# The last stage written out, with x and U split into high and low parts and one block-diagonal rotation per pair

### Which function is being tuned?

```python
U, _ = jnp.linalg.qr(P)                      # P: 288 x 64
R = _rotation(cond, W, b)                    # 64 x 64 for each sequence, expm of a skew matrix
z = jnp.einsum('btn,nd->btd', x, U)
z_rot = jnp.einsum('btd,bde->bte', z, R)
x_rot = x + jnp.einsum('btd,nd->btn', z_rot - z, U)
```

### What does the change do?

`rotate` is written anew. The Python loops over the groups run out in full on every engine; before, the groups between the first and the last were a hardware loop. The transposed x is split into a high part of type fp32r (a copy on ScalarE) and a low part, the rest (a subtraction on VectorE), and so are U and its transpose. The product into the subspace is then high by high, low by high and high by low: six fp32r products of 128 rows and one of 96 rows, which holds the last 32 channels three times. Before, it was three f32 products. The rotation multiplies each pair once, with z laid out block-diagonally (`z_d`, zeros elsewhere), instead of once for each sequence; its result stands twice in the 128 rows of one bank, and becomes a high half and a low half (`dz_r`). The way back is two fp32r products per pair, (high, low) by high and high by low, instead of one in f32. The copies of x for the transposes (`x_s`) go, except for the 32 last channels, written three times by GpSimd, which also doubles the rotation. There is one bank fewer for the rotation (9 jobs on 8 banks in a turn, before 10), and the last group is stored pair by pair.

```diff
--- before.py
+++ after.py
@@ -1473,81 +1473,122 @@
 
     with ExitStack() as ctx:
         m = Memory(nc, ctx)
-        xs, dz, out = [("x", t) for t in range(3)], [("dz", 0), ("dz", 1)], [("out", p) for p in range(GP)]
+        xs, out = [("x", t) for t in range(3)], [("out", p) for p in range(GP)]
         ps = m.banks("rot_ps", 8)
-        jobs = Jobs(m, "rot", ps, xs + dz + [("z",)] + out, xs + [("z",)])
+        jobs = Jobs(m, "rot", ps, xs + [("dz",), ("z",)] + out, xs + [("z",)])
         prod = m.sb("diag_prod", [P, RK])
         pivots = m.sb("pivots", [P, 1])
         sign = m.sb("sign", [RK, 1])
         scale = m.sb("scale", [RK, 1])
         t_scaled = m.sb("t_scaled", [RK, RK])
-        t_tr = m.sb("t_tr", [RK, RK])
-        u = m.sb("u", [P, 3, 2 * RK])
-        u_t = m.sb("u_t", [RK, C])
-        x_s = m.sb("x_s", [P, GP, C])
-        e_s = m.sb("e_s", [P, GP, 2, RK])
-        x_t = m.sb("x_t", [P, 3, TG])
-        z_t = m.sb("z_t", [P, TG])
-        dz_t = m.sb("dz_t", [RK, TG])
-        copied, e_copied, done, stored = m.sem("x_copied"), m.sem("e_copied"), m.sem("rot_done"), m.sem("stored")
+        t_tr = m.sb("t_tr", [RK, 2 * RK])
+        p_rest = m.sb("p_rest", [RK, 3 * CR])
+        x_rest = m.sb("x_rest", [P, 2, GP, 3 * CR])
+        e_two = m.sb("e_two", [P, 2, GP, 2 * RK])
+
+        u_hi, u_lo = m.sb("u_hi", [P, 2, 2 * RK], F32R), m.sb("u_lo", [P, 2, 2 * RK], F32R)
+        u_r = m.sb("u_r", [3 * CR, 2 * RK], F32R)
+        ut_hi, ut_lo = m.sb("ut_hi", [P, C], F32R), m.sb("ut_lo", [RK, C], F32R)
+        x_hi, x_lo = m.sb("xt_hi", [P, 2, TG], F32R), m.sb("xt_lo", [P, 2, TG], F32R)
+        x_r = m.sb("xt_rest", [3 * CR, TG], F32R)
+        z_d = m.sb("z_diag", [P, TG])
+        dz_r = m.sb("dz_parts", [P, TG], F32R)
         basis_step, pivots_done = m.sem("basis_step"), m.sem("pivots_done")
-        root_done, t_turned, u_done, u_copied = m.sem("root_done"), m.sem("t_turned"), m.sem("u_done"), m.sem("u_copied")
+        root_done, t_turned, u_done, ut_done = m.sem("root_done"), m.sem("t_turned"), m.sem("u_done"), m.sem("ut_done")
+        u_high, u_low = m.sem("u_high"), m.sem("u_low")
+        p_ready, x_ready, e_ready = m.sem("p_rest_ready"), m.sem("x_rest_ready"), m.sem("e_ready")
+        z_zeroed, x_high, dz_high, stored = m.sem("z_zeroed"), m.sem("xt_high"), m.sem("dz_high"), m.sem("stored")
         block = ctx.enter_context(nc.Block())
 
         def rows_of(t):
-            return P if t < 2 else CR
+            return P if t < 2 else 3 * CR
 
         @block.gpsimd
         def _(pool):
+            def rest_of_x(g):
+                if g > 1:
+                    jobs.wait_full(pool, g - 3, ("x", 2))
+                pool.tensor_copy(x_rest[:, g % 2].rearrange("p q (r c) -> p q r c", r=3),
+                                 st.x[:, g * GP:(g + 1) * GP, 2 * P:C].unsqueeze(2).to_broadcast([P, GP, 3, CR])
+                                 ).then_inc(x_ready, 1)
+
+            def twice_e(g):
+                if g > 1:
+                    jobs.wait_full(pool, g - 2, ("dz",))
+                pool.tensor_copy(e_two[:, g % 2].rearrange("p q (r k) -> p q r k", r=2),
+                                 st.rotation[:, g * GP:(g + 1) * GP, :].unsqueeze(2).to_broadcast([P, GP, 2, RK])
+                                 ).then_inc(e_ready, 1)
+
+            rest_of_x(0)
+            pool.tensor_copy(p_rest[:].rearrange("k (r c) -> k r c", r=3),
+                             st.p_t[:, 2 * P:C].unsqueeze(1).to_broadcast([RK, 3, CR])).then_inc(p_ready, 1)
             pool.wait_ge(pivots_done, 1)
             pool.tensor_tensor(scale[:], pivots[0:RK, :], st.minus_half[0:RK, 0:1], ALU.pow).then_inc(root_done, 1)
+            pool.memset(z_d[:], 0.0).then_inc(z_zeroed, 1)
+            pool.wait_ge(st.rotation_in, 32)
+            twice_e(0)
+            for g in range(1, GROUPS):
+                rest_of_x(g)
+                twice_e(g)
 
         @block.sync
         def _(sp):
             dst = io["out"].rearrange("(q b) l c -> (b l) q c", b=2)
-            with sp.Fori(0, GROUPS) as g:
-                sp.wait_ge(done, g + 1)
-                sp.dma_start(dst[:, bass.ds(g * GP, GP), :], st.x[:, bass.ds(g * GP, GP), :]).then_inc(stored, 16)
-            sp.wait_ge(stored, 16 * GROUPS)
+            for g in range(GROUPS - 1):
+                for p in range(GP):
+                    jobs.wait_taken(sp, g, ("out", p))
+                sp.dma_start(dst[:, g * GP:(g + 1) * GP, :], st.x[:, g * GP:(g + 1) * GP, :]).then_inc(stored, 16)
+            for p in range(GP):
+                q = (GROUPS - 1) * GP + p
+                jobs.wait_taken(sp, GROUPS - 1, ("out", p))
+                sp.dma_start(dst[:, q:q + 1, :], st.x[:, q:q + 1, :]).then_inc(stored, 16)
+            sp.wait_ge(stored, 16 * (GROUPS - 1 + GP))
 
         @block.scalar
         def _(act):
 
-            def stage_x(g):
-                act.copy(x_s[:], st.x[:, bass.ds(g * GP, GP), :]).then_inc(copied, 1)
-
-            def stage_e(g):
-                act.copy(e_s[:], st.rotation[:, bass.ds(g * GP, GP), :].unsqueeze(2).to_broadcast([P, GP, 2, RK])
-                         ).then_inc(e_copied, 1)
-
-            def take_x(at):
-                for t in (0, 2):
+            def high_x(g, at):
+                for t in range(3):
                     jobs.wait_full(act, at, ("x", t))
-                    act.copy(x_t[0:rows_of(t), t, :], jobs.bank(at, ("x", t))[0:rows_of(t), :]
-                             ).then_inc(jobs.free_of(at, ("x", t)), 1)
-
-            stage_x(0)
-            take_x(-1)
-            act.wait_ge(st.rotation_in, 32)
-            stage_e(0)
-
-            def body(g):
+                    out = x_hi[:, t, :] if t < 2 else x_r[:]
+                    act.copy(out, jobs.bank(at, ("x", t))[0:rows_of(t), :]).then_inc(x_high, 1)
+
+            def take_z(at):
+                jobs.wait_full(act, at, ("z",))
+                for b in range(2):
+                    rows = slice(RK * b, RK * (b + 1))
+                    cp = act.copy(z_d[rows, :].rearrange("k (q b l) -> k q b l", b=2, l=L)[:, :, b, :],
+                                  jobs.bank(at, ("z",))[rows, :].rearrange("k (q b l) -> k q b l", b=2, l=L)[:, :, b, :])
+                cp.then_inc(jobs.free_of(at, ("z",)), 1)
+
+            high_x(0, -1)
+            act.wait_ge(u_done, 1)
+            for t in range(3):
+                n = rows_of(t)
+                out = (u_hi[:, t, :] if t < 2 else u_r[:]).rearrange("p (w k) -> p w k", w=2)
+                act.copy(out, ps[4 + t][0:n, 0:RK].unsqueeze(1).to_broadcast([n, 2, RK])
+                         ).then_inc(u_high, 1)
+            act.wait_ge(ut_done, 1)
+            act.copy(ut_hi[:], ps[7][:, 0:C]).then_inc(u_high, 1)
+            act.wait_ge(z_zeroed, 1)
+            take_z(-1)
+            for g in range(GROUPS):
                 if not is_last(g):
-                    stage_x(g + 1)
-                    take_x(g)
-                    jobs.wait_full(act, g, ("dz", 1))
-                    stage_e(g + 1)
-            for_groups(act, body)
+                    high_x(g + 1, g)
+                jobs.wait_full(act, g, ("dz",))
+                act.copy(dz_r[:], jobs.bank(g, ("dz",))[:]).then_inc(dz_high, 1)
+                if not is_last(g):
+                    take_z(g)
 
         @block.vector
         def _(dve):
-            def take_x(at):
-                jobs.wait_full(dve, at, ("x", 1))
-                dve.tensor_copy(x_t[:, 1, :], jobs.bank(at, ("x", 1))[:]).then_inc(jobs.free_of(at, ("x", 1)), 1)
-
-            def take_z(at):
-                jobs.wait_full(dve, at, ("z",))
-                dve.tensor_copy(z_t[:], jobs.bank(at, ("z",))[:]).then_inc(jobs.free_of(at, ("z",)), 1)
+            def low_x(g, at):
+                for t in range(3):
+                    dve.wait_ge(x_high, 3 * g + t + 1)
+                    r = slice(0, P) if t < 2 else slice(2 * CR, 3 * CR)
+                    out, hi = (x_lo[:, t, :], x_hi[:, t, :]) if t < 2 else (x_r[r, :], x_r[r, :])
+                    dve.tensor_tensor(out, jobs.bank(at, ("x", t))[r, :], hi.bitcast(F32), ALU.subtract
+                                      ).then_inc(jobs.free_of(at, ("x", t)), 1)
 
             jobs.open(dve)
 
@@ -1561,100 +1602,98 @@
             dve.tensor_scalar(scale[:], sign[:], 1.0, scale[:], ALU.add, ALU.mult).then_inc(basis_step, 1)
             dve.wait_ge(basis_step, 3)
             dve.tensor_scalar(t_scaled[:], st.elim[0:RK, RK:P], scale[:], None, ALU.mult).then_inc(basis_step, 1)
-            take_x(-1)
             dve.wait_ge(t_turned, 1)
-            dve.tensor_copy(t_tr[:], ps[7][0:RK, 0:RK]).then_inc(basis_step, 1)
-
-            dve.wait_ge(u_done, 1)
+            dve.tensor_copy(t_tr[:].rearrange("k (r j) -> k r j", r=2), ps[7][0:RK, 0:RK].unsqueeze(1).to_broadcast([RK, 2, RK])
+                            ).then_inc(basis_step, 1)
+            low_x(0, -1)
+
             for t in range(3):
```

(98 more changed lines are left out.)

### What does the profiler show before the change?

How to read it: one execution, slowest core, us unless ns; L and a number is a source line. 1 busy time by engine, 2 the same in 40 slices (tenths; PEclk the granted TensorE clock), 3 DMA queues, 4 the chain that set the end, 5 groups by cost and what they waited for, 6 DMA issues and landing times. The chain is left out here.

```text
span 962.6 us, 17940 instructions
## 1 busy us (share of the span) xinstructions
PE 870.2 (90%) x5737; PEld 760.5 (79%) x5737; DVE 579.2 (60%) x1312; ACT 420.5 (44%) x959; POOL 420.9 (44%) x985
## 2 busy tenths in 40 slices
PE   5806997799999999999999998899999999997997
PEld 1406997698989898998989898798899889975554
DVE  3793645465867667584857677557645755632443
ACT  0423685445355545455344554534532543341330
POOL 1125376025453544444354445555565546563000
PEclk9855999989999999999999999999999999997997
DMA  6943001100101010000001010410110011010122
GB/s 187 299 139 44 1 0 30 39 1 1 26 1 25 0 25 0 0 25 0 25 0 25 0 25 1 70 25 0 25 25 1 24 25 25 0 26 1 49 74 74
DMA packets 35087, 32.67 MB, mean 34 GB/s; under 512 B 13896, under 2 KB 33996, under 8 KB 34994
## 3 DMA queue, kind: packets, MB, share of 16 engines
q1 hardware_dynamic: 30834, 27.59, 11.3%
q10 hardware_dynamic: 4224, 4.72, 1.4%
HBM read 25.34 MB, written 6.96 MB: 34 GB/s over the span
## 5 line engine op out<-in xcount | busy, mean ns | idle before, releaser
L704 POOL TENSOR_TENSOR root<-gram_k,powers 128x1 f32<-128x1 f32 x64 | 39.8, 622 | 244.2 <-ACT square_k L695 244.2
L1235 PE MATMUL scores<-k_t,q_diag 128*128 128x64 f32 x1024 | 120.2, 276 | 1.9 <-ACT q_diag L1042 1.9
L1235 PEld LDWEIGHTS scores<-k_t,q_diag 128*128 128x128 f32 x1024 | 118.1, 193 | 4.2 <-ACT q_diag L1042 2.8
L1064 ACT COPY prob_t<-att_ps 128x512 f32<-128x512 f32 x64 | 34.5, 589 | 150.1 <-PE att_ps L1245 150.0
L825 PE MATMUL mlp_ps<-h_parts,w_hi 128*128 128x512 f32 x288 | 91.4, 398 | 1.9 <-DVEq L758 1.9
L825 PE MATMUL att_ps<-h_parts,wqk_hi 128*128 128x512 f32 x256 | 87.7, 425 | 4.5 <-issue 4.5
L1442 PE MATMUL mlp_ps<-w_hi,g_hi 128*128 128x288 f32 x288 | 85.1, 295 | 0.0
L1444 PE MATMUL mlp_ps<-w_hi,g_lo 128*128 128x288 f32 x288 | 84.9, 295 | 0.0
L1443 PE MATMUL mlp_ps<-w_lo,g_hi 128*128 128x288 f32 x288 | 84.7, 294 | 0.0
L1399 DVE TENSOR_TENSOR g_lo<-g,g_hi 128x512 fp32r<-128x512 f32 x72 | 49.7, 713 | 46.0 <-ACT g_hi L1381 46.0
L1042 ACT COPY q_diag<-att_ps 32x512 f32<-32x512 f32 x128 | 73.8, 576 | 5.8 <-PE att_ps L825 4.6
(11 more groups left out here) (241 smaller groups left out, 2110.0 us busy)
## 6 DMA issues: line engine op xcount, KB each, us to landing
gate<-gates SPq DMA_DIRECT2D x32, 288.0 KB, 4.6
x<-in_x_dram ACTq DMA_DIRECT2D x8, 576.0 KB, 7.9
out_dram<-x SPq DMA_DIRECT2D x8, 576.0 KB, 3.0
l_room<-in_L_cond_W_dram SPq DMA_DIRECT2D x1, 2268.0 KB
ada_room<-in_L_cond_W_ada_dram SPq DMA_DIRECT2D x1, 1728.0 KB
stage<-in_L_cond_W_fc_dram SPq DMA_DIRECT2D x1, 1296.0 KB
ada_room<-in_L_cond_W_fc_dram SPq DMA_DIRECT2D x2, 576.0 KB
skew_dram<-l1t_room SPq DMA_DIRECT2D x1, 1024.0 KB, 6.8
```

The costliest lines, as they stand in the source:

```text
L704: pool.tensor_tensor(self.root[:], self.gram_k[:], st.powers[:, 0:1], ALU.pow)
L1235: mm = pe.matmul(scores[:, i, tok], q_diag[:, t % 2, i, s, :, :], k_t[:, t % 2, tok], start=True, stop=True)
```

### How fast was the old version?

| | before |
|---|---|
| median of 3 runs | 963.71 us (958.06 to 964.63) |
| span of the profiled execution | 962.6 us |
| PE (TensorE products), whole span | 870.2 us, 90% |
| DVE (VectorE), whole span | 579.2 us, 60% |
| ACT (ScalarE), whole span | 420.5 us, 44% |
| POOL (GpSimd), whole span | 420.9 us, 44% |
| mean granted TensorE clock | 0.952 |
| last stage: first transpose to the end of the span | 879.2 to 962.6 us |
| PE busy between 900 and 950 us | 49.09 of 50.00 us |
| DVE, ACT, POOL busy there | 23.11, 15.93, 0.00 us |

### What was expected?

TensorE was taken to set the pace in the last stage. Savings of 8 us in the loop, 2 at the start and 3 at the end summed to 13 us, giving 951 us, range 943 to 964 us.

### What happened to the run time?

The edit hardly moved the run time (-0.45%).

| | before | after |
|---|---|---|
| median of 20 runs | 962.84 us (957.87 to 966.88) | 957.26 us (953.72 to 962.89) |
| span of the profiled execution | 962.6 us | 956.0 us |

The ratio after to before is 0.9955, with a 95% interval of 0.9937 to 0.9973. The change makes the kernel faster by a little under half a per cent. The medians lie 5.6 us apart, the means 4.1 us.

The account below looks back on a forecast made before the run.

Parts of the forecast that it names:

- seven turns of the loop: Last stage's loop: each turn 1.15 us less, seven times, 8 us in all.
- eight products back cost about 1.05 us: Way back in a loop turn: eight products at the MLP's 0.125 us each, about 1.05 us.
- The forecast turn: Last stage's loop: 5.2 + 0.9 + 1.3, about 7.4 us a turn, against 8.56 before.
- The product into the subspace waits for the third low part: Loop turn: the third low part comes about 3.5 us after the transposes begin; TensorE is ready at 2.6.
- The seven products into the subspace: Loop turn: seven products of 512 columns take about 1.6 us.
- The wait for the fourth addition: Loop turn's end: the fourth addition ends about 1.2 us after the last product back; 1.3 us enters the turn.
- The additions: VectorE in a loop turn: four additions, 0.47 us each, beside four subtractions, 4.8 us a turn together.
- The start: Last stage's start: no staging copy and a shorter first entry, against more copies of the basis; 2 us less.
- The end: Last stage's end, clock at 0.55: shorter products and a smaller last store give 3 us.
- The way to the other side: Loop: new waits of 2.2 us a turn bring 1.2 GHz, 971 us; slower by over 1% had chance 0.13.

### Why the gain was a third of the forecast

The forecast was 951 us, 13 us (1.3%) faster, with 8 us of it from seven turns of the loop, 2 from the start and 3 from the end. Measured were 957.26 us, against 962.84 before, and a ratio of 0.9955 (0.9937 to 0.9973): some 4 us by the ratio, 5.6 us between the medians. The time lies in the range of 943 to 964 us, but the kernel did not become faster by over 1%, which had been given the chance 0.58.

**Main cause: the products back alternate between 128 and 64 rows, and TensorE loses some 0.20 us at each switch.** The step of the prediction that failed is "eight products back cost about 1.05 us". It took the pace of the MLP, 0.125 us a product, for products of mostly the same 288 columns. Measured were 0.33 us from one to the next and 2.43 us for the eight in the chain of waits. From the first start to the last end they took 2.57 us, more than the four full-precision products had taken (2.20 us). With the 64-row product alone made 128 rows high, by a lower half of zeros, the same eight took 1.21 us from first start to last end, 0.13 us apart; the turn went from 8.29 to 7.22 us and the kernel to 946.75 us, a ratio of 0.9847 (0.9789 to 0.9906). With the rows left alone and only the order changed, four of 128 rows and then four of 64, the products inside both sets came 0.13 us apart, the turn took 7.82 us and the kernel 950.51 us. So neither the small product nor the bank is slow, only the switch: 0.33 - 0.13 = 0.20 us each. In the traces a product that follows one with the other row count starts together with its weight load, while in an even stream the load runs 0.13 us ahead. The Trainium skill, page "TensorEngine Tiling (Array Packing)", section "Key Properties", says: "Changing tiling mode (not just tile) drains the TensorE". The lost overlap agrees with it, if a product of 64 rows counts as a tiling mode of its own; the runs show the cost of the switch, not what happens inside the engine.

**The loop.** The forecast turn was 7.4 us, against 8.56 before: 1.15 us less. The changed kernel's usual turn took 8.29, only 0.27 less, and with the switches gone it took 7.22. Six turns together gave 0.76 us, as one of them was lengthened by 0.84 us of a lower clock. Term by term:

- The product into the subspace waits for the third low part: forecast at 3.5 us after the first transpose, measured 3.46. Letting the products that need no low part start first took 1.08 us out of a turn and brought the kernel to 950.4 us.
- The seven products into the subspace were put at 1.6 us and took 1.86.
- The eight products back were put at 1.05 us and took 2.43.
- The wait for the fourth addition behind them was put at 1.3 us and took 0.53, since three additions now ran beside the slow products. With the switches gone it took 0.85. The additions were put at 0.47 us each; free of waits they take 0.39.

The prediction also misread the turn before. It had 1.66 us for the way back and 0.66 us of waiting for additions, but the 1.66 us hold only three of the four products, and TensorE was idle for 0.18 us. That didn't enter the forecast turn. What goes with it does: the prediction says that the fourth addition "still" frees the bank of the next transpose, but before it was the third. With 9 jobs in a turn instead of 10 on the same 8 banks the first transposes got the bank of the last addition, and TensorE is idle for 0.55 us there. A layout of banks that gives them an earlier one was not tried; an estimate from these two idle times is 0.4 us a turn in the changed kernel.

**Removing both costs**, the switches by the zeros and the wait by letting the products of high parts alone start early (below: the early high products), gave a turn of 6.16 us and 938.02 us, a ratio of 0.9749 (0.9687 to 0.9811). The two gains add up, 1.07 + 1.08 against 2.13 measured, so neither hid behind the other.

**The start** was put at 2 us and gave 3.1, up to the first transposes of the loop. Half of that is the first product into the subspace, which took 3.35 us instead of 4.83 (the chain of waits, before and then after):

```profile
886.09 4.83 PE rot_ps L1611 x6
882.83 3.35 PE rot_ps L1655 x7
```

The other 1.6 us lie ahead of it. The last stage's first transposes no longer wait for the staging copy on ScalarE, which took 1.15 us; how much of the 1.6 us is its own was not tried. The turn that follows, the seventh of the forecast, took 0.1 us longer than before, so that the stretch as a whole gave 2.9 us.

**The end** was put at 3 us and gave 1.24. The smaller last store did its part: from the last addition's end to the end of the span 2.2 us pass instead of 3.9. But the products of the last group ran at half the clock, as they had before, and the switches cost most there. The page after has this stretch as follows (windows, with the clock after the busy times, and then the first two products back in the timeline):

```profile
945.00:953.00 8.00, 6.14 (x16) 4.07 (x16) 2.36 (x5) 0.58 (x1) 0.00 (x0) 0.53 0.31 111
```

```profile
948.90 0.61 PE L1674 MATMUL rot_ps<-ut_hi,dz_parts 128*128 128x288 f32 x1 [1.40 <-DVE dz_parts L1626]
949.44 0.28 PEld L1675 LDWEIGHTS rot_ps<-ut_lo,dz_parts 64*128 64x128 f32 x1 [0.25 <-issue]
949.44 0.60 PE L1675 MATMUL rot_ps<-ut_lo,dz_parts 64*128 64x288 f32 x1
```

Eight products 0.54 us apart took 4.4 us (948.90 to 953.28), where four full-precision ones had taken 4.19 us. The forecast had expected them to be shorter there. With all products 128 rows high and the early high products, the last group also ran at the low clock, and the eight took 2.30 us. With the 128-row products alone the last group and its store took 7.35 us instead of 10.68, but with the clock at 0.94 in the window that holds most of it.

**The way to the other side** was that new idle time lowers the clock to 1.2 GHz through the loop, which was to give 971 us. The price was put low: the 5.2 us of TensorE's work in the forecast turn, taking twice as long, are 10.4 us, more than the "nearly 10 us" of the whole turn. The granted clock was 1.00 in most of the loop; in the profiled execution it fell once, for about 4 us. The kernel with the 128-row products left TensorE idle for longer (7.21 of 10 us busy against 8.41) and showed 1.00 from 890 to 930 us. More idle time in the turn did not bring the fall in that execution.

### What carries over to other kernels?

Before taking the pace of one stream of products for another, compare the row counts of neighbouring instructions, not only their columns and type: in the profile a weight load that starts together with its product, where others run ahead, marks a switch. A product of 64 rows that is mixed into a stream of 128-row ones was better filled with zeros (7.22 us a turn), or gathered with its like (7.82), than issued in turn (8.29). And when one engine becomes faster in a pipelined loop, follow one turn through the chain of waits; here two costs stood one behind the other in it, and their gains added. Count the instructions of a piece of the chain (`x6` of eight) before taking its length for the whole, and when the number of jobs in a turn changes, look which job's bank the first one gets.

### What did the runs show of the hardware?

- A switch between a product of 128 rows and one of 64 cost about 0.20 us at the full clock (0.33 against 0.13 us between starts), and about 0.30 us at the low one (0.54 against 0.24 us). Mixing 96 rows with 128 cost nothing visible: in the changed kernel the 96-row product began 0.23 us after the one before it, as the 128-row products of 512 columns did, and the first 128-row product back 0.24 us after it.
- The clock fell inside the loop once in the profile of the changed kernel, for some 4 us (8.41 of 10 us busy in the window before), and twice in that of the kernel with the early high products (9.15 of 10 us busy in the window that holds the first fall). It stayed at 1.00 through the loop in the other profiles: with the 128-row products, where TensorE was busy for 7.06 to 7.54 of 10 us; with four products of 128 rows and then four of 64, for 6.68 to 7.69; with the 128-row products and the early high ones, for 8.29 to 9.15; and before the change, for 9.82. Each is one execution. What brings the falls was not tried and stays open.
